# Audio tower with product-key memory: a deeper ring of gathered rows, single-chunk tables, shared scratch

## The diff under test

- The ring of gathered halves has six entries in place of four.
- The dense table is loaded one chunk (64 KB) at a time in place of two, still into four buffers; TensorE waits once per chunk.
- The split of the dense heads' scores into three bf16 parts holds the low part of the first side once, and not four times; TensorE brings that part and the quarters of the second side into place by separate matmuls.
- `spread_i`, `shifted`, `call16`, `gates2`, `outb` and `xT_mid` share memory with other tiles; `top_key` is held in 16 bits; the wait for the stored output stands ahead of the experts' first normalization.

```diff
-RING = 4
+RING = 6
...
-GROUP, TABS = 2, 4
+GROUP, TABS = 1, 4
...
-        xpad = sb("xpad", [C, T_IN + 4])
+        xpad_mid = sb("xpad_mid", [128, T_IN + 4])
+        xpad = xpad_mid[0:C, :]
...
-        xT_mid = sb("xT_mid", [C, T])
+        xT_mid = xpad_mid[C:2 * C, 0:T]
...
-        top_key = sb("top_key", [TP, 2 * HG, TOPK])
+        top_key = sb("top_key", [TP, 2 * HG, TOPK], F16)
...
+        spread_i = scratch[:, 0:HG * OCT * TOPK].rearrange("p (h r k) -> p h r k", h=HG, r=OCT)
...
-        spread_i = sb("spread_i", [TP, HG, OCT, TOPK], F16)
...
-        shifted = sb("shifted", [TP, QUAD, NKEYS])
-        split = sb("split", [TP, NT, HD, 5, 128], BF16)
+        shifted = scratch[:, 0:2 * QUAD * NKEYS].bitcast(F32).rearrange("p (g i) -> p g i", g=QUAD)
+        split = sb("split", [TP, NT, HD, 6 * NKEYS], BF16)
...
                     for part in range(5):
-                        n = 128 if part == 0 else PARTS
                         b = bank("act")
-                        for i in range(NT):
-                            ins = pe.matmul(b[0:n, columns(i)], split[:, i, hd, part, 0:n], identb[0:TP, 0:TP],
-                                            start=True, stop=True)
+                        first = 3 * NKEYS + 48 * (part - 1)
+                        spans = [(0, 0, 128)] if part == 0 else [(0, 2 * NKEYS, NKEYS), (NKEYS, first, 48)]
+                        for p, lo, n in spans:
+                            for i in range(NT):
+                                ins = pe.matmul(b[p:p + n, columns(i)], split[:, i, hd, lo:lo + n], identb[0:TP, 0:TP],
+                                                start=True, stop=True)
                         at["open"].append(full("act", ins))
...
-                step(dve.tensor_tensor(low0, side[:, 0].unsqueeze(2).broadcast_to([TP, n, 4, NKEYS]),
-                                       mid0.unsqueeze(2).broadcast_to([TP, n, 4, NKEYS]), ALU.subtract))
+                step(dve.tensor_tensor(low0, side[:, 0], mid0, ALU.subtract))
...
             def experts():
+                stored = t.n.get("out_ready", 0)
+                dve.wait_ge(out_stored, (t.value("out_ready", stored) + 1) * 16)
                 layer_norm(h_back, xn_moe)
```

More of the change, by code:

```diff
@@ L222, in build @@
         Keys_t = fold[:, GROUPS * C:GROUPS * (C + NKEYS)].rearrange("p (n c) -> p n c", c=NKEYS)
-        X = sb("X", [128, HD // 2, 2, T])
+        X = sb("X", [128, HD, T])
         KV = sb("KV", [TP, 2, NT, HG * E])
         pair_of = sb("pair_of", [128, 128], BF16)
-        call16 = sb("call16", [PARTS, 16])
         part_of = sb("part_of", [PARTS, 8, 2, NKEYS], BF16)
@@ L261, in build @@
         gates = sb("gates", [TP, NT, NEXP])
-        gates2 = sb("gates2", [TP, NT, NEXP])
+        gates2 = logits
         gatesT = xT[0:NEXP, :]
@@ L267, in build @@
         Y = moe
-        outb = sb("outb", [TP, NT, C])
+        outb = xn_moe
+        call16 = outb[0:PARTS, 0, 0:16]
         act_bank = [ctx.enter_context(nc.psum_tensor(f"act_bank{i}", [128, 512], F32)) for i in range(ACT_BANKS)]
@@ L740, in ffn_attention @@
                 drained(base["act_drained"])
-                for g in range(HG // 2):
+                for lo in range(0, HG * E, 128):
                     b = bank("act")
+                    n = min(128, HG * E - lo)
                     for i in range(NT):
-                        ins = pe.transpose(b[:, columns(i)], KV[:, 0, i, g * 128:(g + 1) * 128], ident[0:TP, 0:TP])
+                        ins = pe.transpose(b[0:n, columns(i)], KV[:, 0, i, lo:lo + n], ident[0:TP, 0:TP])
                     full("act", ins)
@@ L747, in ffn_attention @@
                     b = bank("act")
-                    p = 64 * (1 - hd % 2)
+                    p = 64 * (1 - (HG + hd) % 2)
                     for i in range(NT):
-                        ins = pe.transpose(b[0:TP, i * E:(i + 1) * E], X[p:p + E, hd // 2, hd % 2, columns(i)],
+                        ins = pe.transpose(b[0:TP, i * E:(i + 1) * E], X[p:p + E, hd, columns(i)],
                                            ident[p:p + E, p:p + E])
@@ L1043, in ffn_attention @@
                 for hd in range(HD):
-                    p = 64 * (hd % 2)
-                    act.activation(KT[p:p + E, (HG + hd) // 2, :], X[p:p + E, hd // 2, hd % 2, :],
+                    p = 64 * ((HG + hd) % 2)
+                    act.activation(KT[p:p + E, (HG + hd) // 2, :], X[p:p + E, hd, :],
                                    ACT.Copy).then_inc(sems["keys_moved"], 1)
                 t.raised("keys_moved", HD + 1)
-                for g in range(HG // 2):
-                    copy_out(KT[:, g, :], take()[:, 0:T])
+                for lo in range(0, HG * E, 128):
+                    n = min(128, HG * E - lo)
+                    copy_out(KT[0:n, lo // 128, :], take()[0:n, 0:T])
                 for hd in range(HD):
@@ L1195, in head_out @@
                     dve.wait_ge(sems["keys_moved"], t.value("keys_moved", t.n["keys_moved"]))
-                dve.tensor_tensor(X[:, hd // 2, hd % 2, :], acc_bank[:, 0:T], scale_all[:, :],
+                dve.tensor_tensor(X[:, hd, :], acc_bank[:, 0:T], scale_all[:, :],
                                   ALU.mult).then_inc(sems["acc_drained"], 1)
@@ L1265, in split_scores @@
                 side = all_of.rearrange("p (h s) i -> p s h i", s=2)
[L1266 to L1269, removed]
+                high0, mid0, low0 = (split[:, tile, heads, lo:lo + NKEYS] for lo in (0, NKEYS, 2 * NKEYS))
+                by_quarter = split[:, tile, heads, 3 * NKEYS:].rearrange("p h (q r i) -> p h q r i", q=4, r=3)
+                high1, mid1, low1 = (by_quarter[:, :, :, r, :] for r in range(3))
                 quarters = side[:, 1].rearrange("p h (q i) -> p h q i", q=4)
@@ L1713, in experts @@
                 after()
-                stored = t.n.get("out_ready", 0)
-                dve.wait_ge(out_stored, (t.value("out_ready", stored) + 1) * 16)
                 step(dve.tensor_tensor(outb[:, :, :], h_back[:, :, :], moe[:, :, :], ALU.add))
```

## The computation

```python
q = (x @ Wq_pk).reshape(b, n, P, HEADS, DIM_KEY).transpose(2, 0, 1, 3, 4)
sim = jnp.einsum('pbnhd,pkhd->pbnhk', q, pk_keys)
scores, idx = jax.lax.top_k(sim, PK_TOPK)
score = (scores[0][..., :, None] + scores[1][..., None, :]).reshape(b, n, HEADS, PK_TOPK * PK_TOPK)
final_scores, pk_idx = jax.lax.top_k(score, FINAL_TOPK)
...
k = jnp.einsum('bnhk,bnhkd->bnhd', kv_scores, keys_table[ind])
v = jnp.einsum('bnhk,bnhkd->bnhd', kv_scores, values_table[ind])
```

## The kernel as it stood

| what | value |
|---|---|
| time, median of 3 (range) | 7272.14 us (7269.9 to 7273.03) |
| profiled execution, its time and its span | 7273.57 us, 7270.6 us |
| TensorE matmul busy | 4714.8 us (65%) |
| VectorE busy | 3919.3 us (54%) |
| GpSimd busy | 4531.9 us (62%) |
| ScalarE busy | 2257.2 us (31%) |
| granted TensorE clock, mean | 0.768 |
| chain that ended last | PE 39%, DVE 28%, POOL 13%, issue 13%, ACT 4% |

### One profiled run, no edit

How to read it: one execution, slowest core, us unless ns; L and a number is a source line. 1 busy time by engine, 2 the same in 40 slices (tenths; PEclk the granted TensorE clock), 3 DMA queues, 4 the chain that set the end, 5 groups by cost and what they waited for, 6 DMA issues and landing times.

```text
span 7270.6 us, 117350 instructions
## 1 busy us (share of the span) xinstructions
PE 4714.8 (65%) x29424; PEld 3242.7 (45%) x29424; DVE 3919.3 (54%) x17836; ACT 2257.2 (31%) x5754; POOL 4531.9 (62%) x4647
## 2 busy tenths in 40 slices
PE   3546766667676766666667666766766667675656
PEld 2324544445444444444445344444544445353435
DVE  4754664545556564664545555564664555555222
ACT  2213333232333323333232332323333233331322
POOL 1277666666765666666666765666666666766771
PEclk7667777787777877778787787878778787787776
DMA  0022222122221212222122221212222122222220
GB/s 20 18 62 61 55 56 55 52 55 54 59 56 50 58 50 59 55 54 56 51 56 54 58 57 50 57 52 59 55 54 56 50 56 55 59 57 60 64 64 12
DMA packets 235468, 385.04 MB, mean 53 GB/s; under 512 B 92561, under 2 KB 159698, under 8 KB 234773
## 3 DMA queue, kind: packets, MB, share of 16 engines
q0 software_dynamic: 147456, 302.28, 16.4%
q1 hardware_dynamic: 83022, 72.79, 3.4%
q10 hardware_dynamic: 4296, 1.74, 0.1%
HBM read 374.95 MB, written 1.54 MB: 52 GB/s over the span
## 4 chain that ended last, share of the span: by engine, by line
PE 39%; DVE 28%; POOL 13%; issue 13%; ACT 4%; DMA 1%; DVEq 1%; ACTq 0%; POOLq 0%
POOL rows L448 13%; PE acc_bank L571 4%; PE act_bank L608 4%; PE dve_bank L830 3%; PE act_bank L649 3%; DVE Wt L1187 3%; DVE top_at L1254 3%; PE act_bank L696 3%; PE act_bank L818 2%; PE dve_bank L668 2%; PE act_bank L659 2%; DVE top L1249 2%; DVE negmax L1483 2%; PE dve_bank L687 2%; PE act_bank L541 2%
## 5 line engine op out<-in xcount | busy, mean ns | idle before, releaser
L448 POOL DMA_INDIRECT rows<-in_kv_table,index x4608 | 4517.0, 980 | 2583.7 <-issue 1353.5
L571 PE MATMUL acc_bank<-Wt,table 128*128 128x375 f32 x2048 | 1044.6, 599 | 327.8 <-DVE Wt L1187 258.8
L1187 DVE SCALAR_TENSOR_TENSOR Wt<-d_bank,expS 128x375 f32<-128x375 f32 x1024 | 557.6, 546 | 1259.3 <-PE d_bank L551 735.6
L608 PE MATMUL act_bank<-rows,octet_w 128*32 128x128 f32 x9216 | 430.7, 338 | 713.7 <-DMA rows<-in_kv_table,index 599.7
L989 ACT ACTIVATE probs<-act_bank,negmax 125x125 f32<-125x125 f32 (+2 forms) x768 | 360.5, 469 | 1421.6 <-DVE negmax L1483 1372.5
L1483 DVE TENSOR_REDUCE negmax<-act_bank 125x1 f32<-125x125 f32 (+2 forms) x768 | 316.0, 412 | 837.4 <-PE act_bank L651 804.3
L902 ACT ACTIVATE expS<-act_bank 128x375 f32<-128x375 f32 x1024 | 490.8, 483 | 834.1 <-PE act_bank L542 828.4
L608 PEld LDWEIGHTS act_bank<-rows,octet_w 128*32 128x32 f32 x9216 | 310.8, 134 | 846.9 <-issue 842.0
L649 PE MATMUL act_bank<-keys_hidden,QT 128*125 128x125 f32 (+2 forms) x1536 | 568.6, 457 | 169.1 <-ACT probs L989 135.5
L571 PEld LDWEIGHTS acc_bank<-Wt,table 128*128 128x128 f32 x2048 | 442.2, 235 | 465.3 <-issue 427.4
L659 PE MATMUL act_bank<-ident,probs 125*125 125x125 f32 x1536 | 388.3, 339 | 246.6 <-ACT probsT L902 213.3
(11 more groups left out here) (285 smaller groups left out, 7995.1 us busy)
## 6 DMA issues: line engine op xcount, KB each, us to landing
rows<-in_kv_table,index POOLq DMA_INDIRECT x4608
table<-in_dense_table SPq DMA_DIRECT2D x516, 128.0 KB
xpad<-in_x SPq DMA_DIRECT2D x16, 187.5 KB, 3.5
out<-outb SPq DMA_DIRECT2D x16, 93.8 KB
W<-in_w ACTq DMA_DIRECT2D x2, 512.0 KB
Wq<-in_wq ACTq DMA_DIRECT2D x1, 128.0 KB
Wk<-in_wk ACTq DMA_DIRECT2D x1, 128.0 KB
Wv<-in_wv ACTq DMA_DIRECT2D x1, 128.0 KB
```

The source lines that it names most:

```text
L448: pool.indirect_dma_start(rows[:, n % RING, k, :], None, kv_table, bass.IndirectOffsetOnAxis(index[:, tile, at:at + 1], 0)).then_inc(lande ...
L571: pe.matmul(acc_bank[:, 0:T], table[:, at["tab"], c % GROUP, :], Wt[:, c % W_RING, :], start=(l == 0), stop=(l == CHUNKS - 1)).then_inc(se ...
L608: ins = pe.matmul(b[p:p + 32, 0:2 * E], octet_w[:, n % 2, o // 4, 32 * (o % 4):32 * (o % 4 + 1)], rows[:, got % RING, k, :], start=(o % 4 ...
L1187: dve.scalar_tensor_tensor(Wt[:, c % W_RING, :], d_bank[c % D_BANKS][:, 0:T], TOPK + 0.5, expS[:, c % E_RING, :], ALU.is_gt, ALU.mult).the ...
```

## On the chip

Faster: a run takes 5.0% less time than it did.

The kernel after takes 6911.22 us (median; 6898.91 to 6919.56), the kernel before 7272.11 us beside it: ratio 0.9503, 95% interval 0.9486 to 0.9519. That is 361 us less; the two profiled spans differ by 7270.6 - 6917.8 = 352.8 us.

A forecast was written before the change was run, and what follows sets the result against it. The prediction took the loop as bound by the in-order TensorE stream, waiting on gathered rows, VectorE and ScalarE; 7272 - 180 + 50 + 10 - 20 gave about 7130 us, range 7000 to 7240.

The forecast's parts named there:

- where the time was to be had: Gathers in the full turns: GpSimd badly placed in time; 16 gathers, about 20 us, further ahead nearly cover 22.9 us row waits.
- the share that becomes time: TensorE's row waits over the 13 full turns, 298 us: 60% taken as gain, about -180 us.
- a wait taken away partly comes back as a wait for VectorE: TensorE behind the dense weights: row waits removed partly return as waits for VectorE, 33.4 us there in two turns before.
- the turns that fill and empty the pipeline: First and last turns, holding the rest of the 599.7 us of row waits: more lead helps little there.
- what the rest of the change costs and saves: Outside the ring: +50 us for matmuls, +10 us for semaphore waits, -20 us for VectorE work.
- +50 us for 384 more matmuls: Split's low part on TensorE: 24 more matmuls per batch, 233 ns each, at most 89 us, taken as +50 us.
- +10 us for 512 more semaphore waits: Single-chunk table loads on TensorE: lead of about four chunks, some 27 us, so no stall; +10 us.
- -20 us for less work on VectorE: Three quarters of a 691 ns pass, 48 times, about 25 us, and some from 16-bit keys, half on the path.
- The sum: Whole kernel: 7272 - 180 + 50 + 10 - 20 = about 7130 us.

## Afterwards

### Why the prediction was right in direction and wrong in size

**Main cause.** The kernel is 361 us faster because the two more ring entries let GpSimd gather about 20 us further ahead (16 gathers at 1.27 us). TensorE's wait for gathered rows fell from 599.7 to 251.5 us, and with the ring alone set back to four halves (a half is the buffer of eight gathers) the kernel took 7268.13 us, 1.0001 of the time before (0.9990 to 1.0011).

**Right: where the time was to be had.** It was said that GpSimd is badly placed in time and not short of it, and that 16 gathers more of lead would nearly cover the 22.9 us of row waits per full turn. The trace bears that out: over the 12 full turns of the loop, in which all four batches are in flight, the row waits fell from 267.9 us to none that the profile lists. They went wholly, not nearly.

**Wrong: the share that becomes time.** This is the first step that failed. It was said that a wait taken away partly comes back as a wait for VectorE, and 60% of 298 us in the full turns was taken, about -180 us. With the ring alone taken from four halves to six, the 12 full turns lost 304.0 us of row waits and 272 us of time (5226 to 4954 us): nine tenths. The mechanism was there, but small and at another place than the one named. TensorE's wait for the dense weights, which was named, did not grow (197.7 us with four halves, 197.1 us with six), nor much that for the layer norms (194.5 and 197.3 us). One wait for VectorE that the row waits had covered came to light, 24.4 us where TensorE transposes the row numbers of the gathers, 2.2 us at a time, right behind sums at which TensorE had waited 7.7 to 9.7 us for rows. Whether the shared scratch, in which the row numbers now stand, has a part in it was not tested; with the scratch shared and four halves the wait is not there.

The 40% were too much because the other engines did not get ahead while TensorE stood at a row wait. Over the whole kernel, before and after, VectorE's wait for attention scores fell from 804.3 to 616.7 us and ScalarE's for the gathered sums from 982.9 to 611.7 us. So the gap was for the most part idle time for all three at once, and closing it moved them forward together.

From the kernel before to the kernel after the 12 full turns went from 436.3 to 412.8 us each (the first and last set of key scores 5236.2 us apart before, 4954.0 us after): 282 us for 268 us of waits. That this comes out at more than the whole is luck in part. TensorE stood still 242.5 us less, and its matmuls were busy 40.5 us less (3525.99 to 3485.48 us), at a granted clock of 0.79 in place of 0.77.

Over a wide range a microsecond of row wait is about a microsecond of time. With half of the gathers left out, 14.7 us of row waits are left and the span is 6665.4 us; with six halves and all gathers 251.5 us and 6917.8 us; with four halves 636.5 us and 7268.8 us; with three, 1008.1 us and 7735.6 us. The steps of the span per microsecond of wait are 1.07, 0.91 and 1.26, in all 1070.2 us for 993.4 us. The first and the last of these kernels ran once. It holds to some 40 us and no better: three kernels with four halves, whose times agree to 0.1%, have 599.7, 636.5 and 624.0 us of row waits. The step to three halves is above one while the granted clock fell as well, from 0.767 to 0.745.

**Wrong: the turns that fill and empty the pipeline.** It was said that more lead helps little there, and nothing was taken for them. Up to the first full turn 41 us were won (row waits 145.5 to 103.4 us) and behind the last one 30 us (186.3 to 148.1 us), 71 us of the 353. GpSimd is not the slower side all the time there: it stood on a full ring for 199.3 us before and 146.6 us after in the first part, and for 44.9 and 21.7 us in the last, so there too it had time in which to gather further ahead. All of the 251.5 us of row waits that remain lie in these two parts (103.4 + 148.1), and leaving out half of the gathers won 252.4 us of span while the full turns kept their length.

**Wrong: what the rest of the change costs and saves.** Taken were +50 us for 384 more matmuls, +10 us for 512 more semaphore waits, -20 us for less work on VectorE. Measured together, with the ring set back to four halves: nothing, -1.9 us between the medians, with an interval of 0.1% either way. With six halves they were not measured apart from the ring. Of the single terms the runs show this:

- The matmuls were priced at their length from start to end, 233 ns, which overlaps that of their neighbours, and their place was taken to be bound by TensorE. Before the change it was bound by ScalarE, which carries the ten parts out and never waited there. ScalarE's timeline of the kernel before at the opening of a turn (start us, length us, instruction):

```profile
3326.62 0.86 ACT L902 ACTIVATE gT<-act_bank 128x375 bf16<-128x375 f32 x2 [2.35 <-PE act_bank L509]
3327.56 0.47 ACT L902 ACTIVATE auxT<-act_bank 2x375 f32<-2x375 f32 x1
3327.94 3.92 ACT L902 ACTIVATE splitT<-act_bank 128x375 bf16<-128x375 f32 x10
```

  and the timeline of the kernel with only the ring set back, TensorE and ScalarE at the same place:

```profile
3324.92 1.66 PE L525 MATMUL act_bank<-identb,split 125*128 125x125 bf16 x21 [0.32 <-ACT gT L906]
...
3325.43 1.71 ACT L906 ACTIVATE splitT<-act_bank 128x375 bf16<-128x375 f32 x4
...
3326.74 2.61 PE L525 MATMUL act_bank<-identb,split 125*64 125x125 bf16 x33 [0.16 <-issue]
...
3327.30 2.58 ACT L906 ACTIVATE splitT<-act_bank 112x375 bf16<-112x375 f32 x6 [0.16 <-PE act_bank L525]
```

  Ten evictions took 3.92 us back to back before and 4.45 us from first to last after, with 0.16 us of waiting for TensorE; the matmuls rose from 30 to 54, which took 4.43 us, 82 ns each. So this place got about 0.5 us longer; over the 16 batches that makes, by estimate, at most some 8 us. Over the whole kernel the group's busy time rose from 59.3 to 64.6 us, 5 us for 384 matmuls. The Trainium skill (TensorE: Matmul & The Clock Gate, Back-to-back issue gap) says that a stream of weight load and matmul pairs is priced by its spacing and gives some 81 ns each at 128 columns; the opening shown agrees, with 82 ns at 125 (granted clock 0.57 in the 6 us around it; the twelve openings of the full turns lie between 78 and 93 ns).
- No engine was seen to wait for a table. With the loads in pairs again as well as the ring at four, the kernel took 7264.56 us, 0.9997 of the time before (0.9986 to 1.0008).
- The low part on VectorE did get shorter, 33.2 us of busy time to 14.1 us with the ring set back, 19 us where 25 were reckoned, and the time did not follow. The matmuls and this pass were never set back one without the other, so a few microseconds of cost and of saving may stand against each other. The 16-bit keys saved nothing even there (below).

The sum thus missed twice in the same direction: the two ring entries alone won 357 us (7268.13 to 6911.22 us) where 180 were taken, and 40 us of net cost did not come.

### What to carry to other kernels

Where one engine's in-order stream paces the loop, price a wait that it loses at nearly its full length (272 us for 304.0 us in the full turns here), and look for another engine that is late right behind that place; a discount has to be earned by such a row (24.4 us here). An average share of 62% says nothing of a producer that is at its ceiling in bursts and blocked by a full ring between them: compare its pace with the demand by stretch, and buy depth for the longest burst. The Trainium skill (Perfetto Trace Analysis, Optimization Strategy) says that a gap which repeats on the engine that should be saturated can mean too few buffers for the next tile; the trace agrees, with 46 such gaps over 12 turns at four halves and none at six. Sharing scratch, with the rest of the change, was worth nothing by itself (1.0001 of the time here with the ring at four), and two more halves on top of it were worth 351 us of span (7268.8 to 6917.8 us).

### What the runs showed of the hardware

- The granted clock of TensorE went with the row waits. The same 29808 matmuls were 4644.2 us busy at a mean clock of 0.792 with half of the gathers, 4677.1 us at 0.783 with six halves, 4703.7 us at 0.767 with four and 4820.7 us at 0.745 with three. More standing still went with a lower clock, and with three halves in place of four the matmuls of the 12 full turns were busy 106 us longer, on top of 305 us more of row waits.
- Key sums on VectorE from 16-bit inputs in place of 32-bit ones took as long: 57.0 us of busy time for 336 before, 56.8 us with only the ring set back (57.1 us with six halves).
- Loading the tables in half as large pieces nearly doubled the packets of that queue, from 83022 to 156750, and with the ring at four raised its share of the DMA engines from 3.4 to 3.6%; the time did not show it.
- GpSimd's pace of indirect gathers did not depend on the ring: 980, 978 and 979 ns busy each with four, six and three halves. Only the time that it stood on a full ring changed, 1060.8, 701.9 and 1521.0 us.
